# A four-layer graph network on one core: in layer 2, three of every 32 row gathers are made on chip by one-hot products

## The chip, the cores and the metric

The kernel runs on one core of a Trainium2 chip. The metric is the device time of one execution in microseconds; lower is better. The engines are named as in the profile: PE (TensorE, matrix products into PSUM), DVE (VectorE), ACT (ScalarE), POOL (GpSimd, which here does almost nothing but start indirect DMAs) and SP (SyncE, which starts plain DMAs).

## What is computed

Four graph layers run one after the other over the same 3125 nodes with 128 features and the same 100,000 edges, sorted by destination. Every layer normalises the node features, forms a value for each edge from the row of its source node, and adds it up per destination node. The layers differ in how an edge is weighted; layer 2, the one that changes, is the plainest:

```python
h = jnp.maximum(_layernorm(x, axis=-1), 0.0)
x = x + _L2_gnn_ref(h, edge_index, L2_gnn_W, L2_gnn_b, L2_gnn_W_dict, L2_gnn_b_dict)
...
coeff = jax.nn.softmax(x @ W_dict + b_dict, axis=-1)
for k in range(K):
    h = x @ W[k]
    agg = jax.ops.segment_sum(h[src] * norm, dst, num_segments=N) + b[k]
    feat = jax.nn.relu(agg)
    total = total + feat * coeff[:, k % num_atoms, None]
```

The kernel moves the edge sum ahead of the eight products with `W[k]`: it gathers the 128-wide row of each edge's source once, sums per destination, and multiplies afterwards.

## The kernel before

**Steps, hands, bodies.** Edges stand in 832 *steps* of 128 edges. Four steps are a *hand* (`HAND`), 32 steps are a *body* (`BODY`), so a layer has 26 bodies of 8 hands. A layer's edge work is `row_pass(L, W)`. In its loop, POOL issues for every step one indirect DMA (line 349) that fetches 128 table rows from DRAM, one row per partition, into a slot of a ring. The ring has two halves, `ring[0]` (tile `gath`) for even bodies and `ring[1]` (part of the tile `A`) for odd ones, so it holds 64 steps. The first 64 steps are gathered by `first_rows` (line 249); in layer 2 twelve of these (`AHEAD`) are issued before `row_pass`. The other 24 bodies, 768 gathers, come from POOL's loop at line 349. Before each hand of body i+2 POOL waits until that hand of body i has been added up (semaphore `flushed`).

**What layer 2 does with a step.** DVE makes a one-hot of the destinations (`hot`, line 546): `iota_row` compared with a column of `dst_step`. PE waits until the four gathers of the hand have landed (`rows_of`), multiplies one-hot by rows (line 829; two steps accumulate in one PSUM tile) and DVE adds the tile onto the accumulator of its 128 destination nodes (line 727, two additions per hand). ACT only copies the next body's indices into `idx_ring` (line 485). SP has nothing to do in this layer's loop. In DVE's order, iteration h is: one-hots of hand h+1, then the two additions of hand h. Layers 0, 1 and 3 use the same loops with more work on DVE, ACT, PE and SP per step.

**Start of the row pass in layer 2.** DVE copies `hs` into the accumulator (line 519) and makes the one-hots of the first hand, while POOL goes on with `first_rows`. `hs`, a tile with the 25 blocks of 128 nodes by 128 features, holds the scaled normalised features, which is also what the table in DRAM holds.

**Order of the work.** It is written by hand: each engine runs its own instruction stream in program order, and semaphores tie them. In the setup block before layer 0, DVE makes `src_f` (source numbers as floats, 104 partitions by 8 by 128) at line 1307, and writes `keep_rows` over the same memory at lines 1351 and 1352.

Of the kernel before, what the change touches and what calls it, by code (L numbers as in the profile page):

```python
# [18 lines left out]
BF16 = mybir.dt.bfloat16  # L19
# [28 lines left out]

AHEAD = {0: 64, 1: 0, 2: 12, 3: 16}
# [13 lines left out]
def build_gnn(nc, x, src, dst, edge_attr, L0_mask, L0_W, L0_attn, L1_W, L1_We, L1_as, L1_ad, L1_ae,  # L63
              L1_gb, L1_lW, L1_lb, L1_g, L1_b, L2_W, L2_b, L2_Wd, L2_bd, L3_Wp, L3_Ws, L3_as, L3_at, out):
    ctx = ExitStack()
    with ctx:
# [27 lines left out]
        dst_rows = dram("dst_rows", (STEPS, P), BF16)  # L94
        hot_rows = dram("hot_rows", (STEPS // (BODY // 2) * P, BODY // 2 * P), BF16)
# [20 lines left out]
        minus_p = sb("minus_p", [P, 1])  # L116
        ident = sb("ident", [P, P])
# [134 lines left out]
        def row_pass(L, W):  # L252
# [51 lines left out]

            LEAD = 2 if L == 1 else 1
# [25 lines left out]
            with nc.Block() as block:  # L331
                @block.gpsimd
                def _(pool):
                    def body(i, q):
                        pool.wait_ge(idx_copied, i + 1)
                        pool.sem_inc(pool_turns, 1)
                        for h in range(HANDS):

                            if L == 2:
                                pool.wait_ge(flushed, i * (HANDS * GPH) + (h + 1) * GPH)  # L340
                            else:
                                pool.wait_ge(rows_used, i * HANDS + h + 1)
                            pool.sem_inc(pool_turns, 1)
                            if L == 1:
                                pool.wait_ge(dve_rows, i * HANDS + h + 1)
                                pool.sem_inc(pool_turns, 1)
                            for j in range(HAND):
                                s = h * HAND + j
                                pool.indirect_dma_start(ring[q][:, s, 0:width], None, table,  # L349
                                                        bass.IndirectOffsetOnAxis(ap=idx_ring[:, q, s:s + 1], axis=0)).then_inc(rows_of[q][h], 16)  # L350

                    first_rows(pool, L, AHEAD[L], 2 * BODY)
                    with pool.Fori(0, BODIES // 2 - 1) as u:
                        body(u * 2 + 2, 0)
                        body(u * 2 + 3, 1)

                @block.sync
                def _(sp):
                    if L == 2:
                        return  # L360
# [34 lines left out]
                    with sp.Fori(0, BODIES // 2 - 1) as u:  # L395
                        for q in range(2):
                            if L < 2:
                                sp.wait_ge(given, (u * 2 + q) * TURNS + 4)
                                load(u * 2 + q + 2, q)
                            if L == 0:  # L400
                                store_hots(u * 2 + q)
                            reload_dst(u * 2 + q)
                    if L == 0:
                        store_hots(BODIES - 2)
                    reload_dst(BODIES - 2)
# [6 lines left out]
                    if L < 2:  # L412
                        for q in range(2):
                            sp.wait_ge(borders_in[q], 16 * (BODIES // 2))

                @block.scalar
                def _(act):
# [3 lines left out]
                    if L == 3:  # L421
                        act.sem_inc(extras_ready, 2 * HANDS)

# [47 lines left out]
                    def body(i, q, last):  # L471
                        if L == 2:
                            for h in range(HANDS):
                                act.wait_ge(rows_of[q][h], (i + 2 - q) * (8 * HAND))
# [42 lines left out]
                def _(dve):  # L517
# [8 lines left out]
                    if L == 1:  # L526
                        dve.sem_inc(dve_rows, 2 * HANDS)
                    if L == 3:
# [30 lines left out]
                    def rows_landed(i, q):  # L559
                        for h in range(HANDS):  # L560
                            dve.wait_ge(rows_of[q][h], (i + 2 - q) * (8 * HAND))
# [146 lines left out]
                    def body(i, q, last):  # L708
                        for h in range(HANDS):
                            ahead = h + LEAD  # L710
# [7 lines left out]
                            for g in range(GPH):  # L718
# [8 lines left out]
                                dve.tensor_tensor(a, a, ps[:, (h % DEPTH) * GPH + g, 0:W], ALU.add).then_inc(flushed, 1)  # L727
                            if h in stages[L] and not last:
# [4 lines left out]
                    for h in sorted(stages[L]):  # L733
                        stages[L][h](0, 0)
                    if L in (1, 3):
# [5 lines left out]
                def _(pe):  # L741
# [70 lines left out]

                    def body(i, q, last):
                        for h in range(HANDS):
# [3 lines left out]
                            if L == 2:  # L818
                                pe.wait_ge(rows_of[q][h], (i + 2 - q) * (8 * HAND))
# [11 lines left out]
                            mm.then_inc(multiplied, 1)  # L831
                            if h in stages[L] and not last:
# [3 lines left out]

                    if DW:
# [73 lines left out]
        dst_rows_out = sem("dst_rows_out")  # L911
# [80 lines left out]
        with nc.Block() as block:  # L992
            @block.sync
            def _(sp):
# [51 lines left out]
                sp.wait_ge(dst_rows_out, 16)  # L1046

            @block.gpsimd
            def _(pool):
# [10 lines left out]
                pool.wait_ge(iota_set, 7)  # L1060
# [167 lines left out]
            def _(dve):  # L1228
# [121 lines left out]
                dve.wait_ge(rows_kept, 4)  # L1350
                dve.tensor_tensor(keep_rows[0:CH, :, 0], eq_f[0:CH, :, 0], same_block[0:CH, :], ALU.mult)
# [634 lines left out]
```

## Time and profile before

| | us |
|---|---|
| median of 3 runs | 4774.34 (4774.2 to 4784.92) |
| the profiled execution | 4772.16 |
| its span, first to last instruction | 4770.4 |
| PE / DVE / ACT / POOL busy in the span | 2446.3 / 2215.0 / 1460.8 / 3213.6 |
| mean granted clock of TensorE | 0.608 of full speed (1 is 2.4 GHz, 0.5 is 1.2 GHz) |

The page gives each engine's busy time over the whole span, which mixes four layers with different limits. Layer 2's row pass runs from about 2500 to 3540 us. Busy time of POOL is the time in which it makes the descriptors of a gather, not the time in which the rows travel; the time between two gathers that no other engine causes is shown as idle with the releaser "issue".

### The profile page before, as it was taken

The numbers are of one execution on the slowest core, as the hardware profiler recorded it, in microseconds if no ns is written. First come the engines' busy times: TensorE is split into PE (matmuls) and PEld (weight loads), VectorE is DVE, ScalarE is ACT, GpSimd is POOL, SyncE is SP. The second block draws the span as 40 slices with busy tenths as digits, with TensorE's granted clock in tenths as the row PEclk, the third lists the DMA queues.
The fourth block names the chain that finished last, engine by engine and source line by source line (L and its number), as shares of the span: only waits on it lengthen the run. The fifth ranks groups of instructions, "written<-read, shape, count | busy, mean of one in ns | idle before, by whom it ended". The sixth has DMA issues, their size and how long they took to land. (4 is left out here: it accounts for less than half of the span.)

```text
span 4770.4 us, 65864 instructions
## 1 busy us (share of the span) xinstructions
PE 2446.3 (51%) x10228; PEld 1834.5 (38%) x10229; DVE 2215.0 (46%) x8954; ACT 1460.8 (31%) x4384; POOL 3213.6 (67%) x3356
## 2 busy tenths in 40 slices
PE   6444444444267777777734444444454445444443
PEld 6334343434133344343433333333332344444443
DVE  3333333334556666666773222222234445555555
ACT  1344444445066666666620000000013111111111
POOL 4577777775377777777317777777742777777773
PEclk6555555555578888888865555555567555555555
DMA  6333333334223333333212212221121333333332
GB/s 137 101 107 108 108 107 108 107 101 88 64 73 81 82 81 81 82 81 81 35 28 53 53 53 53 53 53 53 53 31 54 83 82 82 82 81 82 82 82 40
DMA packets 170811, 362.98 MB, mean 76 GB/s; under 512 B 61226, under 2 KB 88050, under 8 KB 170110
## 3 DMA queue, kind: packets, MB, share of 16 engines
q0 software_dynamic: 107392, 225.56, 21.3%
q1 hardware_dynamic: 63101, 134.62, 8.8%
q14 instruction: 294, 2.41, 0.2%
q8 instruction: 24, 0.39, 0.0%
HBM read 321.25 MB, written 39.49 MB: 76 GB/s over the span
## 5 line engine op out<-in xcount | busy, mean ns | idle before, releaser
L349 POOL DMA_INDIRECT gath<-table,idx_ring x1536 | 1469.6, 957 | 489.3 <-issue 424.9
L349 POOL DMA_INDIRECT A<-table,idx_ring x1536 | 1475.4, 961 | 468.0 <-issue 429.3
L829 PE MATMUL ps<-weighted,onehot 128*128 128x133 f32 (+2 forms) x4160 | 1156.4, 450 | 352.9 <-DVE onehot L546 181.5
L727 DVE TENSOR_TENSOR A<-A,ps 128x133 f32 (+3 forms) x1664 | 595.2, 358 | 1413.9 <-PE ps L829 796.6
L829 PEld LDWEIGHTS ps<-weighted,onehot 128*128 128x128 f32 x4160 | 896.3, 295 | 537.5 <-issue 354.0
L546 DVE TENSOR_SCALAR onehot<-iota_row,dst_step 128x128 f32<-128x128 f32 x2932 | 653.6, 292 | 82.8 <-issue 74.4
L495 ACT COPY weighted<-weights 128x20 f32<-128x20 f32 (+2 forms) x520 | 108.7, 211 | 1145.0 <-PE ps L829 1133.5
L249 POOL DMA_INDIRECT gath<-table,idx_step x128 | 124.4, 972 | 463.7 <-DMA table<-hs 168.2
L829 PE MATMUL ps<-gath,onehot 128*128 128x128 f32 x832 | 211.7, 436 | 332.6 <-DMA gath<-table,idx_ring 268.5
L829 PE MATMUL ps<-A,onehot 128*128 128x128 f32 x832 | 212.9, 438 | 314.2 <-DMA A<-table,idx_ring 290.6
L485 ACT COPY idx_ring<-idx_step 128x32 int32 (+1 forms) x104 | 22.6, 218 | 1056.8 <-DMA A<-table,idx_ring 485.3
L829 PE MATMUL ps<-a_edge,wbuf 128*128 128x390 f32 x624 | 307.1, 642 | 61.5 <-DVE A L727 36.3
L829 PEld LDWEIGHTS ps<-gath,onehot 128*128 128x128 f32 x832 | 184.1, 326 | 360.0 <-issue 272.8
L829 PEld LDWEIGHTS ps<-A,onehot 128*128 128x128 f32 x832 | 185.2, 328 | 341.8 <-issue 332.1
L502 ACT ACTIVATE weighted<-A,weights 128x128 f32<-128x128 f32 x936 | 289.9, 388 | 0.0
L502 ACT ACTIVATE weighted<-gath,weights 128x128 f32<-128x128 f32 x936 | 289.9, 388 | 0.0
L777 PE MATMUL ps<-ident,topped 128*32 128x128 f32 x104 | 22.9, 303 | 409.9 <-DVE topped L568 336.6
L829 PEld LDWEIGHTS ps<-a_edge,wbuf 128*128 128x128 f32 x624 | 141.9, 242 | 173.9 <-issue 110.5
L556 DVE TENSOR_REDUCE dst_vals<-ps 128x192 f32<-128x576 f32 (+1 forms) x52 | 44.6, 857 | 327.0 <-DMA gath<-table,idx_ring 130.3
L803 PE MATMUL ps<-ident,last_max 128*1 128x128 f32 x26 | 9.7, 371 | 334.8 <-DVE last_max L645 334.8
L777 PEld LDWEIGHTS ps<-ident,topped 128*32 128x32 f32 x104 | 9.4, 109 | 432.5 <-issue 432.4
L770 PE MATMUL ps<-A 128*128 x832 | 66.5, 186 | 183.9 <-issue 182.6
(379 smaller groups left out, 3092.0 us busy)
## 6 DMA issues: line engine op xcount, KB each, us to landing
A<-hot_rows SPq DMA_DIRECT2D x52, 512.0 KB, 3.6
dst_hi<-hot_rows SPq DMA_DIRECT2D x52, 512.0 KB
gath<-table,idx_ring POOLq DMA_INDIRECT x1536
A<-table,idx_ring POOLq DMA_INDIRECT x1536
A<-dst_rows SPq DMA_DIRECT2D x26, 512.0 KB, 5.7
dst_hi<-dst_rows SPq DMA_DIRECT2D x26, 512.0 KB
hot_rows<-A SPq DMA_DIRECT2D x26, 512.0 KB
hot_rows<-dst_hi SPq DMA_DIRECT2D x26, 512.0 KB, 3.0
```

The costliest lines, as they stand in the source:

```text
L249: pool.indirect_dma_start(ring[q][:, r, 0:tables[L].shape[1]], None, tables[L], bass.IndirectOffsetOnAxis(ap=idx_step[:, s:s + 1], axis=0) ...
L349: pool.indirect_dma_start(ring[q][:, s, 0:width], None, table, bass.IndirectOffsetOnAxis(ap=idx_ring[:, q, s:s + 1], axis=0)).then_inc(row ...
L485: act.copy(idx_ring[:, q, :], idx_step[:, bass.ds(i * BODY + 2 * BODY, BODY)] if not isinstance(i, int) else idx_step[:, min(i + 2, BODIES ...
L495: act_last = act.copy(part[:, :, nmul:W], weights[:, q, first:first + part.shape[1], 0:W - nmul])
L502: act_last = act.activation(row_slots(slot + j, 1)[0][1][:, 0, k * D:(k + 1) * D], ring[q][:, s, 0:D], ACT.Copy, scale=weights[:, q, s, k: ...
L546: last = dve.tensor_scalar(hots[(h % SLOTS) * HAND + j], iota_row[:], col, None, ALU.is_equal)
L556: dve.tensor_reduce(dst_vals[:, 0:BODY * DW].rearrange("p (h n) -> p h n", h=2), got, AX.X, ALU.add).then_inc(dst_read, 1)
L727: dve.tensor_tensor(a, a, ps[:, (h % DEPTH) * GPH + g, 0:W], ALU.add).then_inc(flushed, 1)
L770: mm = pe.matmul(ps[:, 6 + half, P + s * n:P + (s + 1) * n], dst_hot[half][:, s, :], parts[:, bass.ds(b, 1), :].rearrange("p o n -> p (o n ...
L777: mm = pe.transpose(ps[0:BODY, 4, k * P:(k + 1) * P], topped[:, :, k], ident[:])
L803: pe.transpose(ps[0:1, 4, 0:P], last_max[:, 0:1], ident[:]).then_inc(turned, 1)
L829: mm = pe.matmul(ps[:, (h % DEPTH) * GPH + j // GROUP, 0:W], hots[s], rhs, start=(j % GROUP == 0), stop=(j % GROUP == GROUP - 1))
```

## The change

Only layer 2 changes its computation path (`PICKS[2]` is 3). In bodies 2 to 25, the first three steps of a body are no longer gathered by POOL. Instead, all of this happens in body i for the rows of body i+2:

- At the start of the layer the table `hs` (25 blocks of 128 nodes) is split into three bf16 parts (`triple`): ACT copies `rest` to bf16, DVE subtracts it from `rest`, twice over, and ACT copies the last remainder.
- SP loads the source numbers of the three steps, broadcast to all 128 partitions (`load_src`, 128 by 384 floats, one DMA per body).
- DVE compares them with the node number of each partition and block (`pick_hots_of`): one instruction per step with 3200 elements per partition and a bf16 result, the transposed one-hots of the step against all 25 node blocks. Both inputs, `pick_src` (in `scan_tmp`) and `node_no`, lie in SBUF.
- PE multiplies each of the 25 one-hots by the block's three parts, 384 columns wide, accumulating in a PSUM bank (`pick`), 13 products after one hand and 12 after the next.
- DVE adds the three parts into the ring slot (`keep_pick`).

For every layer the loop of SP is written in another way (`serve`; the last two turns stand outside the loop) with the same DMAs in the same order. In the setup, POOL makes `node_no` with one more `iota`, SP stores `src_f` to DRAM as `src_rows`, and DVE waits for that store before it overwrites `src_f`.

```diff
+PICKS = {0: 0, 1: 0, 2: 3, 3: 0}
...
+        node_no = sb("node_no", [P, NB])
...
+            PN = PICKS[L]
+            PICK_HANDS = HANDS // PN // 2 * 2 if PN else 0
...
+                rest = hs[:] if L == 2 else tab[:, :, 0:width]
...
+                pick_src = [scan_tmp[:, q * PN * P:(q + 1) * PN * P] for q in range(2)]
...
+            def landed(i, q, h):
+
+                made = PN if h == 0 else 0
+                return (i - q) * (8 * (HAND - made)) + 16 * HAND
...
-                            for j in range(HAND):
+                            for j in range(PN if h == 0 else 0, HAND):
                                 s = h * HAND + j
                                 pool.indirect_dma_start(ring[q][:, s, 0:width], None, table,
...
+                            with sp.Fori(0, BODIES // 2 - 2) as u:
+                                for q in range(2):
+                                    sp.wait_ge(pick_hot, (u * 2 + q + 1) * PN)
+                                    load_src(u * 2 + q + 4, q)
...
+                    if PN and L:
+                        for j in range(3):
+                            if j:
+                                act.wait_ge(part_left, j)
+                            act.copy(triple[:, :, j, :], rest).then_inc(part_cut, 1)
...
+                    if PN and L:
+                        for j in range(2):
+                            dve.wait_ge(part_cut, j + 1)
+                            dve.tensor_tensor(rest, rest, triple[:, :, j, :], ALU.subtract).then_inc(part_left, 1)
+
+                    def pick_hots_of(i, q, k):
+
+                        if k == 0:
+                            dve.wait_ge(src_in[q], (i + 2 - q) * 8)
+                        dve.wait_ge(picked, i * PN + (k - 1 + 2))
+                        row = pick_src[q][:, k * P:(k + 1) * P].unsqueeze(1).broadcast_to([P, NB, P])
+                        dve.tensor_tensor(pick_hots[(q * PN + k) % 2], row, node_no[:].unsqueeze(2).broadcast_to([P, NB, P]), ALU.is_equal).then_inc(pick_hot, 1)
+
+                    def keep_pick(i, q, k):
+
+                        dve.wait_ge(picked, i * PN + (k + 1 + 2))
...
+                        dve.tensor_reduce(ring[q][:, k, 0:width], got, AX.X, ALU.add).then_inc(pick_kept, 1)
...
                     def body(i, q, last):
                         for h in range(HANDS):
+                            if PN and not isinstance(i, int) and h % PICK_HANDS == 0 and h // PICK_HANDS < PN:
+                                pick_hots_of(i, q, h // PICK_HANDS)
...
+                            if PN and not isinstance(i, int) and h >= 3 and (h - 3) % PICK_HANDS == 0 and (h - 3) // PICK_HANDS < PN:
+                                keep_pick(i, q, (h - 3) // PICK_HANDS)
...
+                        for b in range(13 * piece, min(13 * piece + 13, NB)):
+                            mm = pe.matmul(ps[:, pick_banks[(q * PN + k) % 2], 0:3 * width], pick_hots[(q * PN + k) % 2][:, b, :],
+                                           triple[:, b, :, :].rearrange("p j w -> p (j w)"), start=(b == 0), stop=(b == NB - 1))
...
+                            if PN and h and not isinstance(i, int):
+                                pick(i, q, h)
...
+                sp.wait_ge(rows_f, 1)
+                sp.dma_start(src_rows.rearrange("(c s) e -> s c e", c=NCH), src_f[0:CH, :, :]).then_inc(src_rows_out, 16)
                 sp.wait_ge(dst_bf_set, 1)
...
                 dve.wait_ge(rows_kept, 4)
+                dve.wait_ge(src_rows_out, 16)
```

POOL, in the loop of layer 2's row pass, at the first hands of an even body, before:

```order
112 L349 DMA gath<-table,idx_ring 128x128 x4
113 L340 REGISTER_ALU
114 L349 DMA gath<-table,idx_ring 128x128 x4
115 L340 REGISTER_ALU
116 L349 DMA gath<-table,idx_ring 128x128 x4
```

And POOL at the same place after:

```order
113 L372 DMA gath<-table,idx_ring 128x128
114 L363 REGISTER_ALU
115 L372 DMA gath<-table,idx_ring 128x128 x4
116 L363 REGISTER_ALU
117 L372 DMA gath<-table,idx_ring 128x128 x4
```

The first hand has one gather instead of four; the other seven hands keep four, 29 in all.

DVE in the same loop, from the second addition of hand 1 (`A<-A,ps`) to the one-hots of hand 3, before:

```order
1704 L727 TENSOR_TENSOR A<-A,ps 128x128
1705 L546 ISA
1706 L546 TENSOR_SCALAR onehot<-iota_row,dst_step 128x128
1707 L546 ISA
1708 L546 TENSOR_SCALAR onehot<-iota_row,dst_step 128x128
```

And DVE at the same place after:

```order
1708 L813 TENSOR_TENSOR A<-A,ps 128x128
1709 L596 REGISTER_ALU
1710 L598 TENSOR_TENSOR A<-scan_tmp,node_no 128x3200
1711 L628 ISA
1712 L628 TENSOR_SCALAR onehot<-iota_row,dst_step 128x128
1713 L628 ISA
1714 L628 TENSOR_SCALAR onehot<-iota_row,dst_step 128x128
```

The 3200-element comparison stands directly behind an addition and ahead of the next hand's one-hots; the same happens at the start of hand 0 and of hand 4.

PE in the same loop, hands 0 to 2, after (before, only the rows with x4 stood there):

```order
554 L945 MATMUL ps<-gath,onehot 128x128 x4
555 L929 REGISTER_ALU
556 L931 REGISTER_ALU
557 L933 ISA
558 L945 MATMUL ps<-gath,onehot 128x128 x4
559 L919 ISA
560 L920 REGISTER_ALU
561 L922 MATMUL ps<-A 128x384 x13
562 L929 REGISTER_ALU
563 L931 REGISTER_ALU
564 L945 MATMUL ps<-gath,onehot 128x128 x4
565 L922 MATMUL ps<-A 128x384 x12
```

Behind the four products of hands 1 to 6 come 13 or 12 of the new products, 75 in a body.

## Rows read from the trace of the kernel before

**Rows 1.** Windows table: layers 0, 1, 2, 3; columns in its second line.

```profile
core 0: us, PE busy (x) PEld busy (x) DVE busy (x) ACT busy (x) POOL busy (x), PEclk, DMA share, GB/s
200.00:300.00 100.00, 51.10 (x201) 43.92 (x201) 39.57 (x185) 56.18 (x137) 75.92 (x80) 0.50 0.42 116
1500.00:1600.00 100.00, 72.31 (x259) 39.44 (x259) 70.32 (x255) 58.33 (x211) 75.92 (x80) 0.88 0.29 76
2602.00:3522.00 920.00, 375.12 (x1465) 326.26 (x1466) 257.11 (x1102) 5.01 (x23) 695.73 (x737) 0.50 0.21 53
4000.00:4100.00 100.00, 44.93 (x220) 38.52 (x218) 47.32 (x206) 11.68 (x27) 75.92 (x80) 0.53 0.30 76
```

**Rows 2.** Groups by line in layer 2, 2600 to 3500: busy, mean ns | idle before, releasers.

```profile
L349 POOL DMA_INDIRECT A<-table,idx_ring x363 | 343.2, 945 | 110.6 <-issue 87.1 <-DVE A L727 23.5
L829 PE MATMUL ps<-gath,onehot 128*128 128x128 f32 x722 | 185.1, 438 | 265.3 <-DMA gath<-table,idx_ring 250.8 <-DVE onehot L546 14.4
```

**Rows 3.** Line 349 between 2480 and 3620: ns min/median/max, first and last start.

```profile
L349 POOL DMA_INDIRECT gath<-table,idx_ring x384: 940/944/1007, 2566.9 to 3485.4; - x192
L349 POOL DMA_INDIRECT A<-table,idx_ring x384: 940/944/1020, 2606.9 to 3525.6; - x192
```

**Rows 4.** Timeline in layer 2: start us, length us, engine, line, what [idle before <-releaser].

```profile
2800.69 0.94 POOL L349 DMA_INDIRECT A<-table,idx_ring  x1 [0.30 <-issue]
2801.50 0.29 DVE L727 TENSOR_TENSOR A<-A,ps 128x128 f32 x1 [0.64 <-DVE A L727]
2801.71 1.22 DVE L546 TENSOR_SCALAR onehot<-iota_row,dst_step 128x128 f32<-128x128 f32 x4
2801.94 0.94 POOL L349 DMA_INDIRECT A<-table,idx_ring  x1 [0.30 <-DVE A L727]
...
2803.30 2.05 PE L829 MATMUL ps<-A,onehot 128*128 128x128 f32 x8 [2.95 <-DMA A<-table,idx_ring]
...
2814.70 0.87 DVE L546 TENSOR_SCALAR onehot<-iota_row,dst_step 128x128 f32<-128x128 f32 x4 [2.92 <-issue]
2815.67 0.95 POOL L349 DMA_INDIRECT gath<-table,idx_ring  x1 [0.31 <-issue]
```

**Rows 5.** Timeline just before and at layer 2's row pass, POOL and DVE.

```profile
2491.47 0.97 POOL L249 DMA_INDIRECT gath<-table,idx_step  x1 [0.30 <-issue]
...
2492.35 1.21 DVE L1650 TENSOR_TENSOR A<-A 3x1024 f32<-3x1024 f32 x1
2492.75 1.72 POOL L249 DMA_INDIRECT gath<-table,idx_step  x1 [0.30 <-issue]
2493.60 0.74 DVE L1651 TENSOR_SCALAR A<-A,ident 3x1024 bf16<-3x1024 f32 x1
2494.38 2.58 DVE L1653 SCALAR_TENSOR_TENSOR A<-A,ident 3x1024 bf16<-3x1024 bf16 x2
2494.77 1.70 POOL L249 DMA_INDIRECT gath<-table,idx_step  x1 [0.30 <-issue]
```

**Rows 6.** Timeline in layer 3, POOL and DVE.

```profile
3691.28 0.94 POOL L249 DMA_INDIRECT A<-table,idx_step  x1 [0.30 <-issue]
...
3692.47 0.42 DVE L642 TENSOR_TENSOR dst_vals<-dst_vals,keep_s 128x256 f32<-128x256 f32 x1
3692.53 1.19 POOL L249 DMA_INDIRECT A<-table,idx_step  x1 [0.30 <-issue]
```

**Rows 7.** DVE groups between 1100 and 1300: xcount | busy, mean ns | idle.

```profile
L1393 DVE TENSOR_TENSOR hs<-A,small 128x3200 f32<-128x3200 f32 x1 | 3.5, 3493 | 0.0
```

**Rows 8.** PE timeline behind layer 2: bf16 products of 512 columns, clock rising.

```profile
3542.53 0.60 PE L1855 MATMUL ps<-A 3*128 3x512 bf16 x1
...
3544.94 0.39 PE L1855 MATMUL ps<-A 3*128 3x512 bf16 x1
```

**Rows 9.** Setup timeline: DVE makes `src_f`, later overwrites it; DMA store between.

```profile
51.32 0.69 DVE L1307 CAST weighted<-weighted 104x1024 f32<-104x1024 int32 x1 [18.06 <-DMA weighted<-pairs,tile_i]
...
54.63 0.36 SPq L1036 DMA_DIRECT2D dst_rows<-dst_hi  x1
...
74.75 0.17 DVE L1351 TENSOR_TENSOR weighted<-hs,borders_all 104x8 f32<-104x8 f32 x1
```

More of the change, by code:

```diff
@@ L358, in _, with load_src @@
                 def _(sp):
-                    if L == 2:
+                    def load_src(i, q):
+                        first = i * BODY
+                        rows = src_rows[first:first + PN, :] if isinstance(first, int) else src_rows[bass.ds(first, PN), :]
+                        sp.dma_start(pick_src[q], rows.rearrange("s e -> (s e)").unsqueeze(0).broadcast_to([P, PN * P])).then_inc(src_in[q], 16)
+                    if PN:
+                        for q in range(2):
+                            load_src(2 + q, q)
+                    if L == 2:
+                        if PN:
+                            with sp.Fori(0, BODIES // 2 - 2) as u:
+                                for q in range(2):
+                                    sp.wait_ge(pick_hot, (u * 2 + q + 1) * PN)
+                                    load_src(u * 2 + q + 4, q)
+                            for q in range(2):
+                                sp.wait_ge(src_in[q], 16 * (BODIES // 2 - 1))
                         return
@@ L394, in _, with serve @@
                             sp.dma_start(borders[:, q, :, :].rearrange("s a e -> s (a e)"), runs[q * BODY:(q + 1) * BODY, :]).then_inc(borders_in[q], 16)
-                    with sp.Fori(0, BODIES // 2 - 1) as u:
-                        for q in range(2):
[L397 to L402, printed above, removed]
+                    def serve(i, q, more):
+                        if L < 2:
+                            sp.wait_ge(given, i * TURNS + 4)
+                            load(i + 2, q)
+                        if L == 0:
+                            store_hots(i)
+                        reload_dst(i + 1 if L == 3 else i)
+                        if PN and more:
+                            sp.wait_ge(pick_hot, (i + 1) * PN)
+                            load_src(i + 4, q)
+                    if L == 3:
+                        reload_dst(0)
+                    with sp.Fori(0, BODIES // 2 - 2) as u:
+                        for q in range(2):
+                            serve(u * 2 + q, q, True)
+                    for q in range(2):
+                        serve(BODIES - 4 + q, q, False)
                     if L == 0:
                         store_hots(BODIES - 2)
-                    reload_dst(BODIES - 2)
+                    if L < 3:
+                        reload_dst(BODIES - 2)
                     if L == 0:
@@ L414, in _ @@
                             sp.wait_ge(borders_in[q], 16 * (BODIES // 2))
+                    if PN:
+                        for q in range(2):
+                            sp.wait_ge(src_in[q], 16 * (BODIES // 2 - 1))
                 @block.scalar
@@ L734, in _ @@
                         stages[L][h](0, 0)
+                    if PN and L == 0:
+                        cut = 0
+                        for b0, b1 in chunks:
+                            for j in range(3):
+                                cut += 1
+                                dve.tensor_copy(triple[:, b0:b1, j, :], rest[:, b0:b1, :]).then_inc(part_cut, 1)
+                                dve.wait_ge(part_cut, cut)
+                                if j < 2:
+                                    dve.tensor_tensor(rest[:, b0:b1, :], rest[:, b0:b1, :], triple[:, b0:b1, j, :], ALU.subtract).then_inc(part_left, 1)
+                                    dve.wait_ge(part_left, cut - cut // 3)
                     if L in (1, 3):
@@ L835, in body @@
                                 spread_dst(i + 2, h - 6)
+                    if PN:
+                        pe.sem_inc(picked, 2)
                     if DW:
@@ L1059, in _ @@
                 iota(eighths, [[-EA, 8]], by_partition=1)
-                pool.wait_ge(iota_set, 7)
+                iota(node_no[:], [[P, NB]], by_partition=1)
+                pool.wait_ge(iota_set, 8)
                 pool.memset(ea_hi[96:P, (REST - HALF) * P:], 0.0).then_inc(ea_zero, 1)
```

42 lines of the change are left out of this document (38 added, 4 removed).

## The prediction

> **What bounds the kernel now.** I began with the windows table, one stretch per layer [rows 1]. POOL reads the same in each: 80 gathers in 100 us, whatever PE, DVE and ACT do beside it. In layer 2 the others are far from full: of 920 us, or 23 bodies, PE is busy 375 us, DVE 257 us, ACT 5 us. The chain of waits on the page holds only the last instructions, so the order of cause is read from the groups by line [rows 2]: PE's idle time ends nearly always with a gather landing (250.8 of 265.3 us), and POOL's idle time is 0.3 us between gathers, nearly all "issue". Where the table names DVE's addition as POOL's releaser the gap is the same 0.30 us [rows 4], so it is no wait. POOL never waits in layer 2 and everyone waits for it.
>
> The first gather of the loop starts at 2566.9, and the last one into `gath` at 3485.4 [rows 3]. That is 22 bodies and 31 gathers, 22 x 32 + 31 = 735, so 918.5 / 735 = **1.25 us per gather** (0.94 busy and 0.30 between) and 40.0 us per body. One microsecond added to or taken from POOL's stream is one microsecond of the kernel.
>
> **What the change takes away.** Three gathers in each of 24 bodies: 72 x 1.25 = **-90.0 us**, if the 29 others keep their pace (36.2 us a body).
>
> **PE.** Its 64 half products of a body take 16.3 us now (375.12 / 23) [rows 1]. Added are 75 products with 384 columns in bf16. The trace has none; the nearest is 512 columns, 0.60 us long at the half clock of 1.2 GHz and 0.39 us at 2.4 GHz [rows 8]. Three quarters of 0.60 is 0.45 us, an upper end for start to start, since lengths overlap: eight products of line 829 fit in 2.05 us [rows 4], 0.256 each, although each is 438 ns long [rows 2]. The same ratio gives a lower end of 0.26 us. I take 0.32, nearer to the overlapped one: 24 us, in all **40.3 us of PE per body** at half clock, with ends of 36 and 50. PE has POOL's period for it. Against 36.2 us it would be the bound; against the period that I arrive at below, 45.3 us, it fits. PE also has a way out: in layer 1, where it is asked for more (72 of 100 us busy), the granted clock is 0.88 rather than 0.50 [rows 1]. A hand that is late by a few microseconds doesn't hold up POOL: it refills a ring slot 64 steps after its use.
>
> In a sentence apart: the Trainium skill, "TensorE: Matmul & The Clock Gate" (Part 1), gives back-to-back products a start-to-start time of columns divided by the granted clock, which would be 0.32 us for 384 columns at 1.2 GHz; no row of this trace has the shape, and the sum would be the same by it.
>
> **DVE.** Per body it has 11.2 us of work now (257.11 / 23) [rows 1]. Three comparisons of 3200 elements are added. An instruction with two inputs in SBUF and 3200 elements takes 3.49 us [rows 7], so 10.5 us, and three reductions of 384 PSUM elements, an estimated 0.3 to 1 us each. DVE comes to 24 us a body of 36 or more: hidden by POOL's stream as work.
>
> **What the comparison does to POOL.** This is the term that decides. Gathers that start during a DVE instruction with two SBUF inputs come out long. At 2492.75 a gather starts 0.40 us into a 1.21 us TENSOR_TENSOR, which has 0.81 us to go; the gather takes 1.72 instead of 0.94, +0.78. At 2494.77 one starts 0.39 us into the first of two instructions of 1.27 us, 0.88 to go: 1.70, +0.76 [rows 5]. At 3692.53 one starts 0.06 into 0.42 us, 0.36 to go: 1.19, +0.25 [rows 6]. In the last two the addition is what remains of the DVE instruction less 0.12 us; the gather seems to need something about 0.12 us after its start that DVE lets go only at its end (in the first a one-input instruction follows, which may add a little). A gather that started earlier isn't touched: at 2491.47 it is 0.97 long, with the DVE instruction at 2492.35. The one-hots of line 546, with one SBUF input tensor, leave gathers at 0.94 [rows 4]. So I price each comparison at 3.49 us, less the time to the next gather's start, less 0.12.
>
> That time isn't random. DVE goes from its addition on to the next step 0.23 us ahead of a gather (2801.71 and 2801.94) [rows 4], since PE and DVE follow the landings. There the comparisons of hands 2 and 4 will stand: 3.49 - 0.23 - 0.12 = 3.14 us each. The comparison of hand 0 comes at a body's start, where after the loop's branch DVE starts at 2814.70 and the gather at 2815.67, 0.97 us later [rows 4]; with that in every second body the addition is 3.14 or 2.40, mean 2.77. In sum 3.14 + 3.14 + 2.77 = 9.05 us a body, and 24 bodies give **+217.2 us**. The ends: with a gather always as far off as it can be, 3.49 - 1.25 - 0.12 = 2.12, 72 times +153 us; with one always just starting, 3.4, 72 times +245 us. If the mechanism doesn't work on this form, 0 (a rival below). A gain for POOL has no reason.
>
> The body is then 36.2 + 9.05 = 45.3 us, against 40.0.
>
> The rule behind these rows is in the Trainium skill, "SBUF — State Buffer" (Who interferes with whom): a VectorE instruction with two inputs in SBUF contends with a GpSimd instruction that reads SBUF, and the one that has the shared interface keeps it for its whole instruction. By that rule, the trace agrees where DVE is first, as the +0.78, +0.76 and +0.25 us show; it speaks against this change.
>
> **Start of layer 2.** Two subtractions of 3200 elements, also with two SBUF inputs, fall into `first_rows`: at a mean distance of 0.62 us to the next gather 2.75 each, **+5.5 us** (ends 4.2 and 6.8). The three ACT copies (some 3 us each) and the subtractions start DVE's first one-hots 12 us or so later; POOL has 52 gathers, 65 us, until it needs the first freed slot, so that is hidden.
>
> **SP and setup.** SP's new loads are one DMA of 196 KB per body where DMA is 0.21 busy [rows 1]: nothing, and a body of time to land. The rewritten loops issue the same DMAs in the same order: nothing. In the setup the store of `src_f` can go out at 52.0 us, and DVE overwrites it at 74.75 [rows 9]: 22 us of cover. Behind the store in SP's queue is the store of `dst_rows`, wanted only in layer 0. One `iota` of 25 elements on POOL lies far ahead of its first gather. If the cover were gone, each would cost a few us, once: 0, ends 0 and 2.
>
> **The sum.** -90.0 + 217.2 + 5.5 = +132.7 us on the profiled execution's 4772.2 us, 4904.9. The median of the runs is 2.2 us above that execution, so **4907 us**, 2.8% slower.
>
> **Rivals.**
> - *POOL isn't held* (faster). For: the three rows come from gathers of `first_rows` and from other shapes; the comparison reads both inputs with a repeat, and writes bf16. Against: the rows have three instructions with float and bf16 inputs, and the same arithmetic fits two. Then the sum is -90 to -88, PE's clock rises as in layer 1, and the time is 4686 us. It decides from the point where a comparison costs POOL less than the 1.25 us that a gather gives back. The same page of the Trainium skill reports that VectorE's tensor_tensor didn't stall DMAs in a probe and infers that making descriptors needs only the write interface; by that sentence this rival would win, and the rows with +0.76 and +0.25 us speak against it.
> - *PE becomes the bound* without POOL being held: hands 1 to 6 take 2.05 + 12.5 x 0.32 = 6.05 us and two take 2.05, 40.4 us a body at a half clock that doesn't rise, with the ends above 36 to 50; at 40 to 42 it is 4775 to 4825 us, say 4800. Against it: the clock of 0.88 in layer 1 at 72% busy.
> - *POOL is held, but briefly* (about 1.25 us per comparison, as if it could take its turn between parts of a long instruction): nothing is gained, 4774 us. Against it: 1.27 us instructions held it to their end.
> - *The change doesn't do what it says*: excluded, POOL's rows show one gather in place of four.
>
> **Chances.** The forecast 0.82, POOL not held 0.12, PE the bound 0.03, held briefly 0.03. A measurement of this kernel can tell about 0.3%, 14 us, from no change. Faster 0.13, within 0.04, slower 0.83. For the forecast alone the bounds are 4774 - 90 + 153 + 4 = 4841 and 4774 - 90 + 245 + 7 + 2 = 4938. For 8 in 10 I add some 10 us above, since the one-hots directly behind may hold POOL a little longer, and go down to 4800, the PE case.
>
> **What will show it.** In the profile after: the count of gathers at the new line 372 in layer 2 is 696 and POOL's stream has no waits; about 72 of them are 3.3 to 4.3 us long rather than 0.94, each starting within 1.25 us after the start of a line 598 comparison of 3.49 us; the period of a body is 45 us. If instead all are 0.94, the lock is wrong and the layer takes 36.2 us a body; if PE's idle time no longer ends with landings and gathers wait for `flushed`, it is PE. The other three layers must be unchanged within 2 us. It would also be wrong if the distance of 0.23 us were lost because PE lags: then each costs 2.75 rather than 3.0, and the time is 4889 us.

## The result, and the profile after

| | before | after |
|---|---|---|
| median | 4779.5 us (4774.2 to 4784.9, 4 runs) | 4892.2 us (4889.3 to 4901.0, 4 runs) |
| ratio after / before | | 1.0239, 95% interval 1.0218 to 1.0260 |
| span of the profiled execution | 4770.4 us | 4888.4 us |

The change makes the kernel 112.7 us slower by these medians, and 118.0 us by the spans of the two profiled executions. The median of the kernel before is 5 us above the 4774.3 us that the forecast started from, as a fourth run came to 4784.7 us. Forecast were 132.7 us more (4907), in a range of 4800 to some 4950.

The windows table of the kernel after, for the same four kinds of stretch as in [rows 1] (layers 0, 1, 2, 3):

```profile
core 0: us, PE busy (x) PEld busy (x) DVE busy (x) ACT busy (x) POOL busy (x), PEclk, DMA share, GB/s
200.00:300.00 100.00, 46.02 (x185) 39.34 (x183) 36.18 (x168) 53.95 (x129) 75.87 (x80) 0.52 0.41 114
1500.00:1600.00 100.00, 71.77 (x262) 39.01 (x261) 69.88 (x254) 58.04 (x209) 76.48 (x78) 0.89 0.30 76
2640.00:3600.00 960.00, 595.06 (x2959) 406.44 (x2959) 479.51 (x1168) 4.58 (x21) 768.40 (x629) 0.75 0.18 47
4130.00:4230.00 100.00, 45.76 (x236) 39.37 (x237) 52.88 (x231) 12.32 (x29) 76.23 (x79) 0.53 0.30 77
```

Layers 0, 1 and 3 still have 78 to 80 gathers in 100 us. Layer 2 has 629 in 960 us, 1.53 us each instead of 1.25, with POOL *busier* than before: 0.80 of the time instead of 0.76. The time is inside the gathers, not between them. The groups by line in that stretch of layer 2, and who POOL waited for there (us in total, times, longest):

```profile
L372 POOL DMA_INDIRECT A<-table,idx_ring x315 | 389.5, 1237 | 96.0 <-issue 90.2 <-DVE A L813 5.8
L372 POOL DMA_INDIRECT gath<-table,idx_ring x314 | 379.1, 1207 | 95.7 <-issue 92.0 <-DVE A L813 3.7
L922 PE MATMUL ps<-A 128*128 128x384 bf16 x1575 | 360.0, 393 | 0.0
L598 DVE TENSOR_TENSOR A<-scan_tmp,node_no 128x3200 bf16<-128x3200 f32 x63 | 219.6, 3485 | 26.4 <-issue 26.4
```

```profile
POOL gath L372 <- issue: 92.0, 302, 0.3
POOL A L372 <- issue: 90.2, 296, 0.3
POOL A L372 <- DVE A L813: 5.8, 19, 0.3
```

The longest gap between two gathers is still 0.3 us, so POOL doesn't wait for the ring, for PE or for DVE's additions. But the mean gather, 0.945 us before [rows 2], is 1.24 and 1.21. That is 315 x 0.292 + 314 x 0.262 = 174 us, over 63 comparisons of line 598: **2.77 us per comparison**. (All 72 comparisons together lengthen gathers by 200 us, and each of the 72 holds exactly one gather.) Where the time goes is seen in the timeline, at the comparison of hand 2 and at that of hand 4 of one body:

```profile
2783.05 0.29 DVE L813 TENSOR_TENSOR A<-A,ps 128x128 f32 x1 [0.64 <-DVE A L813]
2783.25 3.48 DVE L598 TENSOR_TENSOR A<-scan_tmp,node_no 128x3200 bf16<-128x3200 f32 x1
2783.59 3.96 POOL L372 DMA_INDIRECT gath<-table,idx_ring  x1 [0.31 <-issue]
...
2787.85 0.94 POOL L372 DMA_INDIRECT gath<-table,idx_ring  x1 [0.30 <-issue]
...
2794.95 0.29 DVE L813 TENSOR_TENSOR A<-A,ps 128x128 f32 x1 [0.64 <-DVE A L813]
2795.16 0.55 DVE L608 TENSOR_REDUCE gath<-ps 128x128 f32<-128x384 f32 x1
2795.34 0.94 POOL L372 DMA_INDIRECT gath<-table,idx_ring  x1 [0.30 <-DVE A L813]
2795.62 3.48 DVE L598 TENSOR_TENSOR A<-scan_tmp,node_no 128x3200 bf16<-128x3200 f32 x1
2796.59 3.33 POOL L372 DMA_INDIRECT gath<-table,idx_ring  x1 [0.31 <-issue]
```

The gather that starts 0.34 us behind the comparison takes 3.96 us, and 3.48 - 0.34 - 0.12 + 0.94 = 3.96. The one that starts 0.97 us behind takes 3.33, and 3.48 - 0.97 - 0.12 + 0.94 = 3.33. The arithmetic read from [rows 5, 6] holds to a hundredth of a microsecond, here and at all 72 comparisons: what a gather loses falls short of the rest of the comparison by 0.116 to 0.131 us.

The second place shows what the forecast missed. There the reduction of line 608 stands between the addition and the comparison. It pushes the comparison past the start of one gather (2795.34), and it meets the next one later, at a distance of 0.97 instead of 0.23 us.

### The profile page after: what moved, and what is told of

It is laid out like the page before. It is cut to its first block and busy times, and to the rows that moved or that the text cites. A ratio compares the mean times of both kernels' runs of the same rounds, so it can differ in the third digit from the quotient of the medians.

```text
span 4888.4 us, 70007 instructions
## 1 busy us (share of the span) xinstructions
PE 2727.9 (56%) x12028; PEld 1946.8 (40%) x12029; DVE 2494.7 (51%) x9100; ACT 1470.2 (30%) x4387; POOL 3356.2 (69%) x3285
## 5 line engine op out<-in xcount | busy, mean ns | idle before, releaser
L372 POOL DMA_INDIRECT gath<-table,idx_ring x1500 | 1531.7, 1021 | 478.5 <-issue 429.7
L372 POOL DMA_INDIRECT A<-table,idx_ring x1500 | 1533.1, 1022 | 457.1 <-issue 433.6
L252 POOL DMA_INDIRECT gath<-table,idx_step x128 | 138.1, 1079 | 467.7 <-DMA table<-hs 167.6
L922 PE MATMUL ps<-A 128*128 128x384 bf16 x1800 | 408.9, 391 | 0.0
L945 PE MATMUL ps<-gath,onehot 128*128 128x128 f32 x832 | 159.4, 352 | 259.9 <-DMA gath<-table,idx_ring 125.3
L945 PE MATMUL ps<-A,onehot 128*128 128x128 f32 x832 | 163.0, 358 | 229.2 <-DMA A<-table,idx_ring 192.9
L922 PEld LDWEIGHTS ps<-A 128*128 128x128 bf16 x1800 | 211.4, 117 | 160.8 <-issue 92.1
L598 DVE TENSOR_TENSOR A<-scan_tmp,node_no 128x3200 bf16<-128x3200 f32 x72 | 250.9, 3485 | 29.0 <-issue 29.0
L945 PEld LDWEIGHTS ps<-gath,onehot 128*128 128x128 f32 x832 | 140.2, 252 | 286.7 <-issue 264.4
L945 PEld LDWEIGHTS ps<-A,onehot 128*128 128x128 f32 x832 | 143.5, 258 | 257.8 <-issue 235.8
```

Source lines behind the costliest of these rows:

```text
L252: pool.indirect_dma_start(ring[q][:, r, 0:tables[L].shape[1]], None, tables[L], bass.IndirectOffsetOnAxis(ap=idx_step[:, s:s + 1], axis=0) ...
L598: dve.tensor_tensor(pick_hots[(q * PN + k) % 2], row, node_no[:].unsqueeze(2).broadcast_to([P, NB, P]), ALU.is_equal).then_inc(pick_hot, 1)
L922: mm = pe.matmul(ps[:, pick_banks[(q * PN + k) % 2], 0:3 * width], pick_hots[(q * PN + k) % 2][:, b, :], triple[:, b, :, :].rearrange("p j ...
L945: mm = pe.matmul(ps[:, (h % DEPTH) * GPH + j // GROUP, 0:W], hots[s], rhs, start=(j % GROUP == 0), stop=(j % GROUP == GROUP - 1))
```

## Experiments

All times are medians. The runs were made in series; the kernel before, in the same series, was at 4772.4 (the number in PSUM, the gathers left out, five pieces, the comparison alone), 4772.2 (the reduction behind, 25 instructions, four picks) and 4769.3 us (the last two). The changed kernel itself was in none of them: its 4892.2 us stand beside 4779.5 for the kernel before. One kernel that ran in two series came out 12.7 us apart, so a difference of that size between kernels of different series isn't read as an effect of the edit.

### The number in PSUM: one SBUF input instead of two

```diff
+                        link(dve, dve.tensor_copy(ps[:, 6, 0:NB], node_no[:]))
...
-                        dve.tensor_tensor(pick_hots[(q * PN + k) % 2], row, node_no[:].unsqueeze(2).broadcast_to([P, NB, P]), ALU.is_equal).then_inc(pick_hot, 1)
+                        dve.tensor_tensor(pick_hots[(q * PN + k) % 2], row, ps[:, 6, 0:NB].unsqueeze(2).broadcast_to([P, NB, P]), ALU.is_equal).then_inc(pick_hot, 1)
```

> The changed kernel with one edit: the node numbers that the comparison reads as its second input are first copied into a free PSUM bank, so the comparison has one input in SBUF and one in PSUM; its 3200 elements, its result and its place stay. Theory (POOL is held by a DVE instruction with two SBUF inputs): gathers in the loop of layer 2 are 0.94 us again, a body takes 29 x 1.25 = 36.2 us, and the time falls by 72 x 2.75 = 198 us from 4892 to 4694 us. Rival A (POOL is held by any long DVE instruction, or by its bf16 result): the long gathers stay and the time is 4892 us. Rival B (PE's 75 products then take over as the bound at half clock): gathers are short, but POOL waits for the ring, and the time is about 4780 to 4800 us.

Measured: **4679.1 us**, ratio to before 0.9813 (0.9797 to 0.9829). Timeline of this kernel at a comparison:

```profile
2802.41 3.48 DVE L599 TENSOR_TENSOR A<-scan_tmp,ps 128x3200 bf16<-128x3200 f32 x1
2802.60 0.94 POOL L372 DMA_INDIRECT gath<-table,idx_ring  x1 [0.30 <-issue]
...
2803.85 0.95 POOL L372 DMA_INDIRECT gath<-table,idx_ring  x1 [0.30 <-issue]
...
2805.10 0.94 POOL L372 DMA_INDIRECT gath<-table,idx_ring  x1 [0.30 <-issue]
```

The comparison is as long as before (3.48 us), writes the same bf16 result and stands at the same place in the program, here 0.19 us ahead of a gather. Three gathers start under it and take 0.94 or 0.95 us. Under the other comparisons of this trace, at distances from 0 to 1.2 us, gathers lose nothing either. Where its second input lies is all that differs, and 213 us are gone (206 if each kernel is taken against the kernel before of its own series). That is 15 us under the expected 4694, which the same kernel met in another series (4691.9 us, below). This decides against both rivals: that the instruction is long, or that its result is bf16, does no harm here, and PE doesn't take over. Its granted clock is higher in this stage:

```profile
2640.00:3366.00 726.00, 478.13 (x2790) 333.22 (x2789) 448.72 (x1081) 4.36 (x20) 549.35 (x580) 0.86 0.21 58
```

580 gathers in 726 us are 1.25 us each, with a granted clock of 0.86 instead of 0.50. What PE would do here at half clock no run shows.

### The gathers left out, and nothing put in their place

```diff
-            PN = PICKS[L]
+            LEFT_OUT, PN = PICKS[L], 0
...
-                made = PN if h == 0 else 0
+                made = LEFT_OUT if h == 0 else 0
...
-                            for j in range(PN if h == 0 else 0, HAND):
+                            for j in range(LEFT_OUT if h == 0 else 0, HAND):
```

> The kernel before, in effect: no comparison, product or reduction is made, and POOL still leaves out the three gathers of each body, so three of 32 steps of layer 2 add old rows (the sum is not the reference's). It measures the term -90 us alone. Theory: 4779.5 - 90 = 4690 us, 36.2 us a body. Rival (the gap between gathers is not a fixed price of each gather but of the stream's end, such as rows landing at a fixed rate): less than 60 us is gained, above 4720 us.

Measured: 4687.0 us (one run), 85 us below before, where 90 was the term. One run against a series that spreads over 20 us can't tell 85 from 90. The same stretch of layer 2 has the same 580 gathers as with the number in PSUM:

```profile
2640.00:3366.00 726.00, 316.38 (x1280) 279.68 (x1280) 225.45 (x960) 4.36 (x20) 549.43 (x580) 0.52 0.19 53
```

So the term of -90 us stands as far as one run and this count tell: a gather left out gives back its 1.25 us. And since the kernel with the number in PSUM isn't slower (4679.1 us), all that the change adds on PE, DVE and SP costs nothing measurable once POOL isn't held.

### The comparison in five pieces

```diff
-                        dve.tensor_tensor(pick_hots[(q * PN + k) % 2], row, node_no[:].unsqueeze(2).broadcast_to([P, NB, P]), ALU.is_equal).then_inc(pick_hot, 1)
+                        for b0 in range(0, NB, 5):
+                            last = dve.tensor_tensor(pick_hots[(q * PN + k) % 2][:, b0:b0 + 5, :], row[:, b0:b0 + 5, :],
+                                                     node_no[:, b0:b0 + 5].unsqueeze(2).broadcast_to([P, 5, P]), ALU.is_equal)
+                        last.then_inc(pick_hot, 1)
```

> The changed kernel with each comparison of 3200 elements issued as five of 640 (0.8 us each by the slope of the rows), still with two SBUF inputs. Theory (a gather is held to the end of the one DVE instruction that runs when it asks): a gather loses at most 0.7 us, on average 0.3, and about 2.3 gathers fall into the 3.5 to 4 us of a comparison: 0.7 us each instead of 2.75, time 4892 - 72 x 2.05 = 4745 us. Rival (queued two-input instructions hold it together, as one): the long gathers of 3.3 to 4.2 us stay, about 4892 to 4910 us.

Measured: 4729.6 us, ratio 0.9918 (0.9901 to 0.9934). Timeline at one comparison:

```profile
2813.99 3.77 DVE L599 TENSOR_TENSOR A<-scan_tmp,node_no 128x640 bf16<-128x640 f32 x5 [2.60 <-issue]
2814.53 1.10 POOL L372 DMA_INDIRECT gath<-table,idx_ring  x1 [0.30 <-issue]
2815.94 1.17 POOL L372 DMA_INDIRECT gath<-table,idx_ring  x1 [0.30 <-issue]
2817.41 1.17 POOL L372 DMA_INDIRECT gath<-table,idx_ring  x1 [0.31 <-issue]
```

Five two-input instructions back to back take 3.77 us, a little more than the one. But three gathers get through and lose 0.16 + 0.23 + 0.23 = 0.62 us together, where the one instruction cost 2.77. The gather is held to the end of the piece that runs when it asks and slips in between two, as the theory has it, at 71 of the 72 comparisons. At the first one, in `first_rows`, it doesn't: there a gather that starts 0.42 us into the five pieces takes 4.15 us, which is held through all of them, as the rival has it. Why is open. 71 x 0.62 + 3.21 = 47 us is about the distance to the kernel with the number in PSUM (50 us). The expected 4745 was 15 us too high.

### The comparison alone

PE's products and DVE's reductions are taken out, with the waits that belong to them:

```diff
-                        dve.wait_ge(picked, i * PN + (k - 1 + 2))
...
-                                keep_pick(i, q, (h - 3) // PICK_HANDS)
...
-                                pick(i, q, h)
...
-                                if PN and h == 0:
-                                    pe.wait_ge(pick_kept, (i + 1) * PN)
```

> The changed kernel without PE's 75 products per body and without the reductions on DVE: only the comparisons are made and the three gathers are left out, so three of 32 steps add old rows (the sum is not the reference's). Theory (all that the change costs POOL comes from the comparisons): no lower than the changed kernel; as no reduction stands ahead of the third comparison, its distance to the next gather goes from 0.96 to about 0.25 us, and the time is 4892 + 24 x 0.7 = 4909 us. Rival (PE's products or the reductions cost a part of the time): below 4880 us.

Measured: 4897.9 us (one run). So the whole loss is there without PE's 1800 products and without the reductions. The time is between the changed kernel's 4892 and the expected 4909; as one run it doesn't tell these apart, but its timeline does. At hand 4, with no reduction ahead, the distance is 0.21 us and the gather 4.09 us long:

```profile
2795.61 3.48 DVE L597 TENSOR_TENSOR A<-scan_tmp,node_no 128x3200 bf16<-128x3200 f32 x1
2795.82 4.09 POOL L372 DMA_INDIRECT gath<-table,idx_ring  x1 [0.31 <-DVE A L812]
```

Part of that is given back at hand 0, where in every second body the distance is 1.0 us in the mean, as it was foreseen for the forecast (0.97) [rows 4]. In this trace the 72 comparisons lengthen gathers by 214 us, 14 more than in the changed kernel; the forecast, which left the reductions out of its distances, had 217.

### The reduction behind the comparison

```diff
                                 pick_hots_of(i, q, h // PICK_HANDS)
+                            if PN and not isinstance(i, int) and h in (4, 6):
+                                keep_pick(i, q, (h - 4) // PICK_HANDS)
...
-                            if PN and not isinstance(i, int) and h >= 3 and (h - 3) % PICK_HANDS == 0 and (h - 3) // PICK_HANDS < PN:
-                                keep_pick(i, q, (h - 3) // PICK_HANDS)
...
+                            if PN and not isinstance(i, int) and h == 7:
+                                keep_pick(i, q, 2)
```

> The changed kernel with each reduction that keeps a picked step put behind the next comparison instead of ahead of it. It tests what set the distance of the third comparison to the next gather, 0.96 us instead of the 0.23 us that was forecast. Theory (the 0.55 us reduction ahead pushed that comparison past one gather's start, so it met the next one later): the distance goes back to 0.25 us, each third comparison costs 3.1 instead of 2.4 us, and the time rises by 24 x 0.7 = 17 us from 4892 to about 4909 us. Rival (PE's products delay DVE and set the distance): no change, 4892 us.

Measured: 4905.8 us, ratio 1.0269 (1.0242 to 1.0295), against the changed kernel's 1.0239 (1.0218 to 1.0260). The median is 14 us above the changed kernel's, where 17 were expected, but the two stood in different series and their intervals overlap; the trace settles it:

```profile
2807.84 0.29 DVE L815 TENSOR_TENSOR A<-A,ps 128x128 f32 x1 [0.64 <-DVE A L815]
2808.04 3.48 DVE L598 TENSOR_TENSOR A<-scan_tmp,node_no 128x3200 bf16<-128x3200 f32 x1
2808.26 4.08 POOL L372 DMA_INDIRECT gath<-table,idx_ring  x1 [0.30 <-DVE A L815]
2811.44 0.55 DVE L608 TENSOR_REDUCE gath<-ps 128x128 f32<-128x384 f32 x1
```

With PE's products in place and only the reductions moved, the third comparison is back at a distance of 0.22 us; over its 24 occurrences it costs 3.12 instead of 2.42 us, and all 72 comparisons cost 220 instead of 200 us. The reduction's 0.55 us, on an engine that isn't the bound, set what POOL paid.

### One number per instruction: 25 one-input instructions

```diff
-                        row = pick_src[q][:, k * P:(k + 1) * P].unsqueeze(1).broadcast_to([P, NB, P])
-                        dve.tensor_tensor(pick_hots[(q * PN + k) % 2], row, node_no[:].unsqueeze(2).broadcast_to([P, NB, P]), ALU.is_equal).then_inc(pick_hot, 1)
+                        for b in range(NB):
+                            last = dve.tensor_scalar(pick_hots[(q * PN + k) % 2][:, b, :], pick_src[q][:, k * P:(k + 1) * P], node_no[:, b:b + 1], None, ALU.is_equal)
+                        last.then_inc(pick_hot, 1)
```

> The changed kernel with each comparison made by 25 instructions of 128 elements with one SBUF input and a per-partition number (the form of the destinations' one-hots), bf16 result, instead of one with two SBUF inputs. DVE has more to do: 25 x 0.2 = 5 us a step instead of 3.5, some 28 us of a body. Theory (two SBUF inputs hold POOL, one does not): gathers stay near 0.94 us, time as with the number in PSUM, about 4680 us. Rival (a run of one-input float instructions with a bf16 result also shuts POOL out, since it may use both of DVE's ways into SBUF): gathers that fall into the 5 us are long, and the time is above 4750 us.

Measured: 4702.6 us, ratio 0.9853 (0.9824 to 0.9883). Timeline under one of these runs:

```profile
2807.34 4.82 DVE L598 TENSOR_SCALAR A<-scan_tmp,node_no 128x128 bf16<-128x128 f32 x24 [2.82 <-issue]
2808.39 1.03 POOL L372 DMA_INDIRECT gath<-table,idx_ring  x1 [0.30 <-issue]
2809.72 1.06 POOL L372 DMA_INDIRECT gath<-table,idx_ring  x1 [0.30 <-issue]
2811.09 0.96 POOL L372 DMA_INDIRECT gath<-table,idx_ring  x1 [0.30 <-issue]
```

This saves nearly all: no gather is held for a whole run. But gathers under it come out up to 0.12 us longer, which under the comparison with its number in PSUM they don't. The median is 23 and 11 us above the two series of the PSUM form; in POOL's loop gathers are lengthened by 12.2 us in sum against 2.4 with the number in PSUM, about 10 us more, the rest can be the spread between series.

Whether a one-input instruction holds a gather at all isn't decided by this. One of the 25 starts about every 0.2 us and takes 0.28, so one that held a gather to its own end could cost it no more than 0.16 us, and 0.12 is seen. Other rows say that some one-input instructions do hold (last section).

### Four picks instead of three

Built on the kernel with the number in PSUM. The fourth comparison stands at hand 6, its 25 products behind hand 7, its reduction at the body's end; the source numbers of odd bodies move to the free tile `weighted`:

```diff
-PICKS = {0: 0, 1: 0, 2: 3, 3: 0}
+PICKS = {0: 0, 1: 0, 2: 4, 3: 0}
...
+                            if PN == 4 and not isinstance(i, int) and h == 7:
+                                keep_pick(i, q, 3)
...
+                                if PN == 4 and h == 7:
+                                    pick(i, q, 8)
```

> The kernel with the number in PSUM, and four steps per body picked instead of three: POOL gathers 28. The fourth comparison stands at hand 6, its 25 products behind hand 7, its reduction at the body's end, where DVE waits for PE. Theory (POOL is the only bound, each gather left out gives 1.25 us): 24 x 1.25 = 30 us less than with three, about 4649 us. Rival (PE or DVE, now more than 30 us of a 35 us body, takes over): PE's 25 products in a row hold up hand 0, POOL waits for the ring, and the time is 4680 us or more.

Measured: 4664.1 us, ratio 0.9767 (0.9743 to 0.9791), only 15 us below the three. The two stood in different series, so both ran again side by side:

> The kernel with the number in PSUM and three picked steps again, on the same chip and in the same rounds as the one with four, since the earlier two stood in different series: 4679 and 4664 us, 15 us apart, though in the traces POOL's stream in layer 2 was 30 us shorter with four. Theory (each gather left out gives 1.25 us to the end): 30 us above the one with four, about 4683. Rival (the 15 us are all that reaches the end): 15 us above.

> The kernel with the number in PSUM and four picked steps again, beside the one with three. Theory: 30 us below it, about 4653 us. Rival (a part of the gain is lost behind layer 2): 15 us below it, about 4665 us.

Measured: three picks 4691.9 us (0.9829, 0.9814 to 0.9844), four picks **4658.6 us** (0.9760, 0.9743 to 0.9776). The distance is 33 us, twice what the separate series gave, and close to 24 x 1.25 = 30. POOL is still the bound: its longest gap between two gathers in this stretch is 0.31 us. Windows table of layer 2 with four picks:

```profile
2640.00:3366.00 726.00, 542.51 (x3384) 380.88 (x3381) 540.43 (x1167) 4.57 (x21) 549.21 (x581) 0.91 0.23 60
```

POOL keeps its 1.25 us (726 / 581), but PE and DVE are now both busy three quarters of the time; a fifth pick was not tried. This is the fastest kernel of the study, 2.4% below before.

## Why the prediction was right, and where it was off

**What bounds the kernel.** Right: POOL's stream. Leaving three gathers of each body out gave 85 us (one run), and one more, 28 instead of 29, gave 33 us.

**The price of a comparison.** The mechanism and its arithmetic were right, read from three rows of other shapes [rows 5, 6]; the experiment with PSUM shows that in this comparison it is the second SBUF input. The size was 217.2 us forecast and 72 x 2.77 = 199 us measured. The step that failed is "There the comparisons of hands 2 and 4 will stand", 0.23 us ahead of a gather: at hand 4 a reduction stands in between, and the addition to the gather is 2.42 us in the mean of 24 instead of 3.14. Hands 2 and 0 came to 3.07 and 2.84 us, forecast 3.14 and 2.77, which cancels. So 24 x 0.72 = 17 us is the difference of the term. The code of the change has that reduction (`keep_pick`, at the end of hand 3) ahead of the comparison of hand 4; it was counted as DVE work and not as a shift in time.

The prediction also named 4889 us, at 2.75 us per comparison, as the sign that PE lags and the distance is lost. The measured 4892 and 2.77 look like it, but that isn't the cause: at hand 2 the distance is 0.34 and 0.23 us in the mean of even and of odd bodies with PE's products behind it, and moving the reductions alone brought hand 4 back to 0.22.

Two readings in this step were too simple. The hold doesn't begin about 0.12 us after the gather's start: gathers that started 0.084 to 0.109 us *ahead* of a comparison (one in the changed kernel, three without the reductions) weren't touched, and the latest one untouched started 0.011 us behind it; 0.12 is only what the loss falls short of the comparison's rest. And "The one-hots of line 546 [...] leave gathers at 0.94" holds for the row shown, not always (last section); in layer 2 itself they lengthen a gather by at most 0.08 us, before and after the change.

**Taken away.** -90.0 us: right as far as one run tells.

**The start of layer 2.** Forecast +5.5 us. The two gathers under the subtractions:

```profile
2504.65 3.49 DVE L590 TENSOR_TENSOR hs<-hs,A 128x3200 f32<-128x3200 f32 x1 [1.19 <-ACT A L479]
2505.83 3.13 POOL L252 DMA_INDIRECT gath<-table,idx_step  x1 [0.30 <-issue]
...
2511.06 3.49 DVE L590 TENSOR_TENSOR hs<-hs,A 128x3200 f32<-128x3200 f32 x1 [2.92 <-ACT A L479]
2511.76 3.61 POOL L252 DMA_INDIRECT gath<-table,idx_step  x1 [0.30 <-issue]
```

They lose 2.19 and 2.67 us, 4.9 together. With -90.0 and with the measured 199.4 and 4.9 the sum is +114.3 us; layer 2's last gather starts at 3641.8 instead of 3525.6 us [rows 3], 116.2 later, of which 1.4 us were there before its row pass began. That leaves 114.8; behind layer 2 the two executions are 1.8 us apart.

**PE.** The forecast put 40.3 us of PE per body at half clock, and said that the clock may rise. The 0.32 us per product was right: at 2782.00 us, at a granted clock of 0.50, weight loads of line 922 start 0.32 us apart. The clock did rise, to 0.75 in the mean of the layer, and PE is busy 595 us in 960, or 27 us in a body of 44.3. The rival of PE as the bound needed a clock that stays at half: with nothing holding POOL it was granted 0.86, and PE kept up.

**Setup and SP.** Nothing, as forecast: in the kernel after, the store of `src_rows` is issued at 51.92 us, POOL's first gather starts at 61.37 (before 61.50), and DVE overwrites the tile at 74.62 (before 74.75).

## What to carry to other kernels

An engine's busy share doesn't tell whether it is free to help: DVE had 70% of layer 2 to spare, but a long DVE instruction with both inputs in SBUF stops the next gather that POOL starts until it ends. Ask of each instruction put beside a stream of indirect DMAs where its inputs lie; moving one small operand to PSUM turned a loss of 2.4% into a gain of 1.7 to 1.9% here, and cutting the instruction into five turned it into a gain of 0.8%. Don't take one SBUF input as safe either, but look in the trace for gathers that start under the instruction. Where waits follow a fixed rhythm, half a microsecond of other work ahead of the long instruction changes what it costs, so read the order around it, not only the sum of the durations.

## What was not expected of the hardware

- The held gather loses the rest of the DVE instruction less 0.12 us, from 0.42 us instructions to 3.48 us ones; a mean over a random distance would have been 2.75 us, but the real distances are bunched at 0.2 to 0.4 and near 1.0 us by the rhythm of the landings. By the Trainium skill, "SBUF — State Buffer" (SBUF: two separate sides), the one of the two that starts first keeps the shared interface for its whole instruction; for DVE first, the trace of the changed kernel agrees at all 72 comparisons. The other way round it isn't seen: comparisons that start while a gather runs (2795.62, with the gather of 2795.34) take 3.48 us as all others do. Only two, which start within 0.011 us of a gather, leave that gather at 0.94 us and are 3.51 and 3.53 us long themselves.
- The Trainium skill, "SBUF — State Buffer" (Who interferes with whom), reports a probe in which tensor_tensor didn't stall a DMA, and infers that making descriptors needs the write interface, which tensor_tensor doesn't take. For these indirect gathers the measurement decides: 3.96 us instead of 0.94.
- Two SBUF inputs aren't the only form that holds a gather. In the kernel before, a copy with one SBUF input does it at the start of layer 2's row pass, and so do four of the destinations' one-hots in a row in layer 1:

```profile
2500.20 1.83 DVE L519 COPY A<-hs 128x3200 f32<-128x3200 f32 x1 [3.24 <-PEq L1604]
2500.79 2.05 POOL L249 DMA_INDIRECT gath<-table,idx_step  x1 [3.01 <-SPq L331]
```

```profile
1718.75 0.86 DVE L546 TENSOR_SCALAR wbuf<-iota_row,dst_step 128x128 f32<-128x128 f32 x4
1718.75 1.68 POOL L349 DMA_INDIRECT A<-table,idx_ring  x1 [0.30 <-issue]
```

Both fit the same arithmetic: 1.83 - 0.59 - 0.12 + 0.94 = 2.06, and 0.86 - 0.00 - 0.12 + 0.94 = 1.68. The copy stands in the changed kernel too, with the same 2.05 us, so it is in neither term of the sum. But gathers under such one-hots in layer 2 of the kernel before take 0.94 to 1.02 us, and those under 25 one-input instructions in a row 1.07 or less; what makes the difference isn't shown. Gathers under the long comparison with an SBUF and a PSUM input are never lengthened.

- The granted clock of TensorE in layer 2 was 0.50 before, 0.52 with the comparison alone, 0.76 in the changed kernel, 0.86 with the number in PSUM and 0.91 with four picks, while PE was busy 41, 35, 62, 66 and 75% of the stretch from 2640 to 3366 us. PE was the bound in none of them.
